# A pair stage in runs of three steps and expert down products one block later, straight-line on TensorE

## The chip, the cores and the metric

The kernel runs on one core of one Trainium2 chip. The metric is the device time of one execution in microseconds. Before the change three runs took 3999.72 to 4000.28 us, median 4000.16 us.

## The reference

The input x is 4 batches of 1024 tokens of 256 floats. Two residual layers follow each other, each on a layernorm of its input. The first is a ternary attention over 16 channels of rank 64, the second a block with a dense path and a sparse path of experts. Cut to what the change touches:

```python
# layer 1, on z = layernorm(x)
qz_u = (z @ u.T * SCALE).reshape(bsz, seq_len, C, R).transpose(0, 2, 1, 3)
qz_v = (z @ v.T * SCALE).reshape(bsz, seq_len, C, R).transpose(0, 2, 1, 3)
qh = sigmoid(einsum('bcsr,bctr->bcst', qz_u, qz_v))
qh_v1 = einsum('bcst,bctr->bcsr', qh, qz_v)
qh_v2 = einsum('bcst,bcsr->bctr', qh, qz_u)
x = x + (merge(qh_v1) @ u + merge(qh_v2) @ v) * SCALE
# layer 2, sparse path, on xt = layernorm(x): 8 experts, the 2 best of each token
g = silu(einsum('td,edh->eth', xt, ew1)) * einsum('td,edh->eth', xt, ew3)
eo = einsum('eth,ehd->ted', g, ew2)
moe_out = sum(topw[:, :, None] * take_along_axis(eo, topi[:, :, None], axis=1), axis=1)
```

Layer 2 also has softmax attention with 16 heads of 16 and a dense feed-forward of width 1024; neither is touched.

## The kernel before, in words

The stages follow each other: layernorm, factor records, **the pair stage** (`stage_pairs`, layer 1), layernorm, router, QKV, **the expert stage** (`stage_experts`), attention, its output product, the dense feed-forward with the gather of the expert rows. Products of full precision are made of three: high by high, high by low and low by high part.

**Pair stage.** Two channels make a pair, one in each half of the 64+64 rows. There are 8 pairs and 4 batches, so 32 turns, two to a loop pass. A turn has 32 steps. For step s, `f_step` (line 351) makes F, a 128x1024 piece of the scores of both channels, in 12 matmuls that run in concurrent pairs, each on 64 of the array's 128 rows; ScalarE makes the sigmoid of it (`sigmoid`, line 458, `f_ps` to `probs`); `msg_step` (line 362) multiplies it with the natural-order factors `nat`, in matmuls on all rows and 64 columns, and accumulates over 8 blocks into `acc`. In the order of TensorE, F of two steps stands ahead of the messages of the two steps before: 16 groups of two a turn.

```python
kind, blk, chunk = s // 16, s % 16 // 2, s % 2
```

So both chunks of a kind accumulate side by side, in two banks of `acc`, and finish together, after steps 15 and 31. ScalarE then rounds a finished accumulator to `msg_high` (`msg_split`, 453) and VectorE makes `msg_low` (`low`, 484). Next to the steps a turn has 12 jobs, each through one of two banks of `misc`: 4 `g_job` (374, 24 matmuls of 128x256 with their pair: the output product of the turn before, which VectorE adds to `total`, 511), 4 `p_job` (391, the projections of the next turn; 491 keeps them, 497 and 499 split them) and 4 `n_job` (400, transposes of the projections; 505 keeps them as `nat`). The tables `G_AT`, `P_AT`, `N_AT` say behind which group of two a job stands; it follows that group's messages, and 4 groups of 16 have none. A job waits until the job two before it has been read (`misc_read`, count - 1). One DMA of 1 MB a turn (line 309) loads the whole factor record `w`.

**Expert stage.** The rows are sorted by expert into 72 blocks of 128. For a block b TensorE turns the rows (`turn_rows`, T, 2 transposes, 1259), makes both up products (`up_rows`, U, 6 matmuls, 1269), turns the gate (`turn_gate`, G, 2 transposes, 1278) and makes the down product (`down_rows`, D, 6 matmuls, 1288). ScalarE and VectorE make the high and low part behind T (1327, 1376), silu and gate behind U (1332, 1382), high and low part behind G (1337, 1387); ScalarE copies D's result (1343). SyncE loads rows (1223) and stores results (1229). The weights are chosen by a number that TensorE's sequencer loads from `routing.expert` (`expert_of`, 1295). TensorE's program is a loop of 17 laps of four blocks, with its five loads at the head of each lap, and four blocks behind it; a block's order is T(b+2), U(b+1), G(b), D(b):

```python
owner = [expert_of(lap * LAP + i) for i in range(LAP + 1)]
```

## Time and profile before

| | |
|---|---|
| median of 3 runs | 4000.16 us |
| profiled execution, its own time | 3998.86 us |
| its span | 3997.4 us |
| TensorE busy | 3569.0 us, 89% |
| ScalarE / VectorE busy | 1753.2 us (44%) / 1404.4 us (35%) |
| mean granted TensorE clock | 0.943 of full |
| pair stage on TensorE | about 76 to 2365 us |
| expert stage on TensorE | 2585.7 to 3008.6 us |

Times are microseconds from the start of the span. PE is TensorE, PEld its weight load, PEldq the sequencer that issues both, ACT ScalarE, DVE VectorE, SPq SyncE's DMA queue. PEclk is the granted clock: 1.00 is 2.4 GHz, 0.50 is 1.2 GHz. A timeline row gives start, duration, engine, line, operation, output<-input, and in brackets the idle time before it and what ended it. Matmuls overlap in the array, so the distance from start to start says what one costs, and the duration does not. "issue" means that the engine waited for nothing that the profile shows.

### The profile page before, as it was taken

How to read it: one execution, taken by the hardware profiler on the slowest of the kernel's cores; microseconds unless marked ns; L12 is line 12 of the kernel's file. 1: busy time of each engine (PE TensorE's matmuls, PEld its weight loads, DVE VectorE, ACT ScalarE, POOL GpSimd, SP SyncE). 2: the span in 40 equal slices, each digit the busy share in tenths (PEclk: the TensorE clock that was granted, in tenths of full speed). 3: DMA queues.
4: the chain of work that ended last, by engine and by line, in shares of the span. 5: the costliest groups of instructions: out<-in, count | busy, mean ns of one | idle time of the engine just before them, and what ended most of it. 6: DMA issues, size and time to landing. Idle time of an engine off the chain costs nothing. (4 is left out here: it accounts for less than half of the span.)

```text
span 3997.4 us, 58289 instructions
## 1 busy us (share of the span) xinstructions
PE 3569.0 (89%) x20077; PEld 2097.5 (52%) x20078; DVE 1404.4 (35%) x3265; ACT 1753.2 (44%) x2520; POOL 254.5 (6%) x316
## 2 busy tenths in 40 slices
PE   4999999999999999999999976666667999998997
PEld 3555555555555555555555544444454555556886
DVE  4121212212122121221212134322226777777556
ACT  4444444444444444444444442322222655555433
POOL 0000000000000000000000003300001111113111
PEclk9999999999999999999999987777776999999998
DMA  6100001000001000001000015711114433334122
GB/s 249 46 12 12 22 12 43 11 22 12 12 22 33 22 11 12 22 12 43 12 14 20 12 59 197 265 45 45 45 41 77 79 65 63 60 61 134 48 68 73
DMA packets 133628, 210.77 MB, mean 53 GB/s; under 512 B 12144, under 2 KB 102160, under 8 KB 128016
## 3 DMA queue, kind: packets, MB, share of 16 engines
q1 hardware_dynamic: 125072, 182.12, 16.4%
q0 software_dynamic: 8320, 25.17, 1.9%
q8 instruction: 188, 3.08, 0.3%
q14 instruction: 48, 0.39, 0.0%
HBM read 129.38 MB, written 77.59 MB: 52 GB/s over the span
## 5 line engine op out<-in xcount | busy, mean ns | idle before, releaser
L458 ACT ACTIVATE probs<-f_ps 128x1024 f32<-128x1024 f32 x1026 | 994.4, 1021 | 1192.6 <-PE f_ps L351 1192.6
L362 PE MATMUL acc<-probs,nat 128*64 128x512 f32 x4096 | 992.6, 606 | 0.0
L362 PEld LDWEIGHTS acc<-probs,nat 128*64 128x64 f32 x4096 | 248.9, 136 | 476.0 <-issue 328.2
L351 PE MATMUL f_ps<-uv_high 64*128 64x512 f32 x2052 | 460.4, 445 | 5.6 <-issue 3.2
L902 ACT ACTIVATE att_probs<-att_st 128x1024 f32<-128x1024 f32 (+3 forms) x388 | 297.4, 812 | 269.4 <-PE att_st L831 269.1
L351 PE MATMUL f_ps<-uv_low,uv_high 64*128 64x512 f32 x2052 | 406.5, 393 | 0.0
L351 PE MATMUL f_ps<-uv_high,uv_low 64*128 64x512 f32 x2052 | 402.0, 388 | 0.0
L814 PE MATMUL att_s<-att_k_stack,att_q_stack 96*128 96x512 f32 x836 | 301.2, 410 | 42.0 <-DMA att_q_stack<-qk_low 22.3
L491 DVE TENSOR_SCALAR proj<-misc 128x512 f32<-128x512 f32 x132 | 91.2, 692 | 675.5 <-PE misc L391 675.5
L351 PEld LDWEIGHTS f_ps<-uv_high 64*128 64x128 f32 x2052 | 192.3, 184 | 219.2 <-ACT probs L458 106.3
L937 DVE CUSTOM_DVE_ANT_0 att_unused<-att_s,att_mask 128x128 bf16<-128x128 f32 (+3 forms) x554 | 254.8, 484 | 94.1 <-PE att_s L814 90.2
L511 DVE TENSOR_TENSOR total<-misc,total 128x512 f32<-128x512 f32 x132 | 91.3, 691 | 556.5 <-PE misc L374 556.5
L814 PEld LDWEIGHTS att_s<-att_k_stack,att_q_stack 96*128 96x128 f32 x836 | 151.7, 201 | 195.1 <-DVE att_top L937 85.5
L391 PE MATMUL misc<-z_high,w 128*128 (+1 forms) x528 | 200.4, 421 | 24.9 <-DMA w<-packed_factors 24.5
L505 DVE COPY nat<-misc 128x512 f32<-128x512 f32 x132 | 91.1, 691 | 365.9 <-PE misc L400 365.9
L374 PEld LDWEIGHTS misc<-w,msg_high 128*128 128x128 f32 x1056 | 162.6, 191 | 106.1 <-issue 103.8
L351 PEld LDWEIGHTS f_ps<-uv_high,uv_low 64*128 64x128 f32 x2052 | 194.0, 185 | 45.5
L374 PE MATMUL misc<-w,msg_high 128*128 128x256 f32 x1056 | 208.5, 296 | 1.4 <-DVE msg_low L484 1.4
L935 DVE TENSOR_REDUCE att_top<-att_s 128x1 f32<-128x512 f32 x282 | 193.7, 687 | 36.2 <-PE att_s L814 35.9
L351 PEld LDWEIGHTS f_ps<-uv_low,uv_high 64*128 64x128 f32 x2052 | 194.1, 186 | 21.9
L831 PE MATMUL att_st<-att_q_stack,att_k_stack 97*128 97x512 f32 (+2 forms) x776 | 205.2, 356 | 0.3 <-ACT att_probs L902 0.3
L391 PEld LDWEIGHTS misc<-z_high,w 128*128 128x128 f32 x528 | 100.2, 190 | 147.7 <-issue 104.9
(223 smaller groups left out, 4477.4 us busy)
## 6 DMA issues: line engine op xcount, KB each, us to landing
w<-packed_factors SPq DMA_DIRECT2D x34, 1024.0 KB, 4.8
sorted_rows<-zeros SPq DMA_DIRECT2D x72, 128.0 KB, 2.1
moe_rows<-sorted_rows SPq DMA_DIRECT2D x72, 128.0 KB, 2.0
sorted_out<-moe_res SPq DMA_DIRECT2D x72, 128.0 KB, 1.7
att_k_stack<-qk_high SPq DMA_DIRECT2D x36, 256.0 KB, 7.1
att_q_stack<-qk_high SPq DMA_DIRECT2D x72, 128.0 KB, 5.8
att_v_win<-v_aug SPq DMA_DIRECT2D x18, 512.0 KB, 9.7
packed_factors<-factor_records SPq DMA_DIRECT2D x8, 1024.0 KB, 9.5
```

Of the source, the lines that this page charges most:

```text
L351: last = nc.tensor.matmul(f_ps[:, s % 2, h, :], mine[part, kind, rows], other[part, 1 - kind, cols], start=(n == 0), stop=(n == 2))
L362: last = nc.tensor.matmul(acc[h * R:(h + 1) * R, chunk, :], nat[par][:, kind, blk, h * R:(h + 1) * R], probs[:, s % 4, h, :], start=(blk = ...
L374: last = nc.tensor.matmul(misc[:, g % 2, j * D:(j + 1) * D], lhs[:, kind, tok], w[slot][:, rhs, :], start=(n == 0), stop=(n == 5))
L391: last = nc.tensor.matmul(misc[:, p % 2, :], lhs, rhs, start=(n == 0), stop=(n == 5))
L458: nc.scalar.activation(probs[:, s % 4, :, :], f_ps[:, s % 2, :, :], ACT.Sigmoid).then_inc(probs_ready, 1)
L491: nc.vector.tensor_scalar(proj[:, which, chunk * CHUNK:(chunk + 1) * CHUNK], misc[:, p % 2, :], SCALE, None, ALU.mult).then_inc(misc_read, 1)
L511: nc.vector.tensor_tensor(part, misc[:, g % 2, :].rearrange("p (j d) -> p j d", j=2), part, ALU.add).then_inc(misc_read, 1)
L814: nc.tensor.matmul(s_ps[:, bank, 0:n], q_stack[slot][0:96, h, qb * P:(qb + 1) * P], k_stack[slot][0:96, h // 2, c * CHUNK:c * CHUNK + n], ...
L831: last = nc.tensor.matmul(st[:, u % 2, h, lo:CHUNK], k_stack[slot][0:97, pr, kb * P:(kb + 1) * P], q_stack[slot][0:97, 2 * pr + h, c * CHU ...
L902: nc.scalar.activation(probs[:, g % (AHEAD + 1), 2 * pr:2 * pr + 2, lo:CHUNK], st[:, u % 2, :, lo:CHUNK], ACT.Exp).then_inc(exp_ready, 1)
L935: nc.vector.reduce_max(acc, s_ps[:, bank, 0:n], AX.X).then_inc(max_done, 1)
L937: nc.vector.tensor_tensor_reduce(out=unused[:, bank, 0:n], in0=s_ps[:, bank, 0:n], in1=mask[:, CHUNK - n:], scale=1.0, scalar=BIG, op0=ALU ...
```

## The change

**Pair stage.** Each 8 steps become runs of 3, 3 and 2: 12 runs a turn. For n = 0 to 11, TensorE's order is F of run n+1, then a job (every run has one), then the messages of run n. The steps of one accumulator now follow each other (`place`), so `acc` is one bank, finished after steps 7, 15, 23 and 31, and each of the four groups waits at its start for `low` of the group before. `misc` is one bank too: a job waits for the reading of the job just before it. `f_ps` has three slots of two banks, `probs` two runs of three. VectorE's and ScalarE's orders follow. The record is loaded in two halves, each by its own DMA: `natural` after the four g jobs, `turned` after the four p jobs, a turn earlier than it is used.

**Expert stage.** D(b-1) takes D(b)'s place, the 72 blocks stand in a straight line with one load of an expert's number each, placed behind U, and ScalarE's `g_part(b+1)` comes ahead of `res_part(b)`.

```diff
+    GROUPS = STEPS // BLK
+    RUNS = [[g * BLK + i for i in run] for g in range(GROUPS) for run in ((0, 1, 2), (3, 4, 5), (6, 7))]
...
-        f_ps = ctx.enter_context(nc.psum_tensor("f_ps", [P, 2, 2, CHUNK], F32))
-        acc = ctx.enter_context(nc.psum_tensor("acc", [P, 2, CHUNK], F32))
-        misc = ctx.enter_context(nc.psum_tensor("misc", [P, 2, CHUNK], F32))
+        f_ps = ctx.enter_context(nc.psum_tensor("f_ps", [P, 3, 2, CHUNK], F32))
+        acc = ctx.enter_context(nc.psum_tensor("acc", [P, CHUNK], F32))
+        misc = ctx.enter_context(nc.psum_tensor("misc", [P, CHUNK], F32))
...
-        P_AT = {5: 0, 6: 1, 8: 2, 9: 3}
-        N_AT = {10: 0, 11: 1, 12: 2, 13: 3}
+        P_AT = {4: 0, 5: 1, 6: 2, 7: 3}
+        N_AT = {8: 0, 9: 1, 10: 2, 11: 3}
+
+        def place(s):
+
+            return s // 16, s % 8, s % 16 // 8
...
+            for slot in range(2):
+                load(slot, slot, 0, turned_in)
+                load(slot, slot, 1, natural_in)
...
-                    load_w(1 - par, turn + 1)
+                    load(1 - par, turn + 1, 1, natural_in)
+                    sp.wait_ge(misc_read, turn * JOBS + NEW + 8)
+                    load(par, turn + 2, 0, turned_in)
...
             def g_job(slot, g, count):
-                pe.wait_ge(misc_read, count - 1)
+                pe.wait_ge(misc_read, count)
...
+                    for n, run in enumerate(RUNS):
+                        ahead = n + 1 < len(RUNS)
+                        if not ahead:
                             pe.wait_ge(split_done, turn * 2 + 4)
...
+                        for s in RUNS[n + 1] if ahead else RUNS[0]:
+                            pe.wait_ge(probs_ready, (turn if ahead else turn + 1) * STEPS + sigmoid_of(s) + 1)
+                            f_step(par if ahead else 1 - par, s)
+                        if n in G_AT:
+                            if n == 0:
+                                pe.wait_ge(msg_low_ready, 2 + turn * GROUPS)
+                                pe.wait_ge(natural_in, 32 + turn * 16)
+                            g_job(1 - par, G_AT[n], base + G_AT[n])
...
+                        for s in run:
+                            msg_step(par, s, turn)
...
-                    for g in range(4):
+                    for g in range(3):
                         add_g(g, base + g)
+                    low(0, turn)
+                    add_g(3, base + 3)
                     keep_proj(0, base + 4)
                     keep_proj(1, base + 5)
+                    low(1, turn)
                     split(1 - par, 0, turn + 1, base + 6)
-                    low(0, turn)
-                    low(1, turn)
...
+            owner = [expert_of(b) for b in range(2)]
             pe.wait_ge(w_ready, E)
-            up_rows(0, 0, expert_of(0))
-            with pe.Fori(0, B // LAP - 1, 1) as lap:
-                owner = [expert_of(lap * LAP + i) for i in range(LAP + 1)]
-                for i in range(LAP):
-                    b = lap * LAP + i
-                    turn_rows(i + 2, b + 2)
-                    up_rows(i + 1, b + 1, owner[i + 1])
-                    turn_gate(i, b)
-                    down_rows(i, b, owner[i])
...
+            up_rows(0, 0, owner[0])
+
+
+            for b in range(B + 1):
                 if b + 2 < B:
-                    turn_rows(i + 2, b + 2)
+                    turn_rows(b + 2, b + 2)
                 if b + 1 < B:
-                    up_rows(i + 1, b + 1, owner[i + 1])
-                turn_gate(i, b)
-                down_rows(i, b, owner[i])
+                    up_rows(b + 1, b + 1, owner[b + 1])
+                if b + 2 < B:
+                    owner.append(expert_of(b + 2))
+                if b < B:
+                    turn_gate(b, b)
+                if b >= 1:
+                    down_rows(b - 1, b - 1, owner[b - 1])
```

The program's order on TensorE shows the pair stage's first group and run. Before, the first pass of the loop: F of two steps, their messages, then g_job 0 (`L374`); `waits` names the semaphores that a row waits for.

```order
L351 MATMUL f_ps<-uv_high,uv_low 128x512 x2
L429 ISA
L360 ISA [waits probs_ready,misc_read]
L362 MATMUL acc<-probs,nat 64x512 [waits msg_low_ready]
L362 MATMUL acc<-probs,nat 64x512
L360 REGISTER_ALU [waits probs_ready]
L362 MATMUL acc<-probs,nat 64x512 [waits msg_low_ready]
L362 MATMUL acc<-probs,nat 64x512
L368 REGISTER_ALU [waits msg_low_ready]
L374 MATMUL misc<-w,msg_high 128x256 [waits misc_read]
```

Now, at the same place, behind F of three steps (`L395` is g_job, `L383` the messages).

```order
L371 MATMUL f_ps<-uv_high,uv_low 128x512 x2
L447 ISA
L448 ISA [waits msg_low_ready]
L389 ISA [waits natural_in]
L395 MATMUL misc<-w,msg_high 128x256 [waits misc_read]
L395 MATMUL misc<-w,msg_high 128x256
L395 MATMUL misc<-w,msg_low 128x256
```

The job has moved between F and the messages, and its wait for `msg_low` stands one group of messages earlier.

The expert stage on TensorE, before: the gate's transposes and the down product of the same block, behind U (`L1269`).

```order
L1269 MATMUL moe_up<-moe_w_low,moe_z_high 128x512
L1269 MATMUL moe_up<-moe_w_high,moe_z_low 128x512
L1278 MATMUL moe_gate_t<-ident,moe_gate 128x128 [waits moe_gate_done]
L1278 MATMUL moe_gate_t<-ident,moe_gate 128x128
L1288 ISA [waits moe_res_done,moe_g_ready]
L1288 MATMUL moe_down<-moe_w_high,moe_g_high 128x256
```

Now, in every block of the straight line (`L1290` is U, `L1299` G, `L1309` D of the block before).

```order
L1290 MATMUL moe_up<-moe_w_low,moe_z_high 128x512
L1290 MATMUL moe_up<-moe_w_high,moe_z_low 128x512
L1316 TENSOR_LOAD routing_expert
L1316 ISA x2
L1299 MATMUL moe_gate_t<-ident,moe_gate 128x128 [waits moe_gate_done]
L1299 MATMUL moe_gate_t<-ident,moe_gate 128x128
L1309 ISA [waits moe_res_done,moe_g_ready]
L1309 MATMUL moe_down<-moe_w_high,moe_g_high 128x256
```

A load of an expert's number now stands in each block between U and G, and the `moe_g_ready` that D waits for belongs to the block before.

The order on VectorE in the pair stage, now, for the first part of a turn (`L503` is `low`, `L530` the addition of a g job, `L510` the keeping of a projection):

```order
L530 TENSOR_TENSOR total<-misc,total 128x512 [waits misc_ready]
L500 ISA
L503 SCALAR_TENSOR_TENSOR msg_low<-acc,msg_high 128x512 [waits msg_high_ready]
L528 REGISTER_ALU
L530 TENSOR_TENSOR total<-misc,total 128x512 [waits misc_ready]
L509 REGISTER_ALU
L510 TENSOR_SCALAR proj<-misc 128x512 [waits misc_ready]
```

`low` of the first accumulator stands between the third and the fourth addition; before, it stood behind the first split.

## Rows read from the trace of the kernel before

**Rows 1.** Windows, the two stages: stretch, length, busy PE, PEld, DVE, ACT, POOL, PEclk, DMA

```profile
90.00:2361.00 2271.00, 2262.98 (x13085) 1171.22 (x13086) 478.01 (x642) 1065.31 (x1155) 5.37 (x6) 1.00 0.06 21
2585.00:3009.00 424.00, 263.31 (x1148) 207.90 (x1148) 90.95 (x215) 94.34 (x286) 0.00 (x0) 0.79 0.14 42
```

**Rows 2.** Windows, a lap's last two blocks and the next lap's first

```profile
2814.00:2822.00 8.00, 5.29 (x32) 4.24 (x30) 2.55 (x6) 2.64 (x8) 0.00 (x0) 1.00 0.18 58
...
2827.00:2833.00 6.00, 4.84 (x16) 3.76 (x16) 1.27 (x3) 1.32 (x4) 0.00 (x0) 0.50 0.09 26
```

**Rows 3.** Timeline of TensorE in the pair stage, at the end and start of turns

```profile
1010.41 0.51 PE L351 MATMUL f_ps<-uv_high 64*128 64x512 f32 x2
...
1011.46 0.40 PE L351 MATMUL f_ps<-uv_low,uv_high 64*128 64x512 f32 x2
1011.70 0.39 PE L351 MATMUL f_ps<-uv_high,uv_low 64*128 64x512 f32 x2
1012.01 1.94 PE L362 MATMUL acc<-probs,nat 128*64 128x512 f32 x8
1013.88 0.50 PE L351 MATMUL f_ps<-uv_high 64*128 64x512 f32 x2
...
1017.33 0.51 PE L374 MATMUL misc<-w,msg_high 128*128 128x256 f32 x2
...
1018.51 0.40 PE L374 MATMUL misc<-w,msg_high 128*128 128x256 f32 x2
1018.75 0.28 PE L374 MATMUL misc<-w,msg_low 128*128 128x256 f32 x1
1018.96 0.50 PE L351 MATMUL f_ps<-uv_high 64*128 64x512 f32 x2
...
1088.03 0.51 PE L374 MATMUL misc<-w,msg_high 128*128 128x256 f32 x2
```

**Rows 4.** Timeline of the pair stage's end: last messages, their rounding, the last g jobs

```profile
2355.51 1.94 PE L362 MATMUL acc<-probs,nat 128*64 128x512 f32 x8
...
2356.76 1.34 ACT L453 ACTIVATE msg_high<-acc 128x512 fp32r<-128x512 f32 x2
...
2358.88 0.51 PE L374 MATMUL misc<-w,msg_high 128*128 128x256 f32 x2 [1.42 <-DVE msg_low L484]
```

**Rows 5.** Timeline of TensorE at the pair stage's start: transposes of the first projections

```profile
88.00 1.97 PE L400 MATMUL misc<-ident,proj 128*128 128x128 f32 x8 [1.50 <-DVE nat L505]
```

**Rows 6.** Timeline of one block of the expert stage, TensorE and one row of VectorE

```profile
2814.40 0.38 PE L1259 MATMUL moe_rows_t<-ident,moe_rows 128*128 128x128 f32 x2
...
2816.01 0.38 PE L1278 MATMUL moe_gate_t<-ident,moe_gate 128*128 128x128 f32 x2
...
2817.18 0.42 DVE L1387 TENSOR_TENSOR moe_g_low<-moe_gate_t,moe_g_high 128x256 fp32r<-128x256 f32 x1
...
2817.75 0.38 PE L1288 MATMUL moe_down<-moe_w_high,moe_g_high 128*128 x1 [1.35 <-DVE moe_g_low L1387]
2817.97 0.28 PE L1288 MATMUL moe_down<-moe_w_low,moe_g_high 128*128 x1
...
2818.56 0.38 PE L1259 MATMUL moe_rows_t<-ident,moe_rows 128*128 128x128 f32 x2
```

**Rows 7.** Timeline of TensorE: the first matmuls of two laps in succession

```profile
2802.90 0.66 PE L1259 MATMUL moe_rows_t<-ident,moe_rows 128*128 128x128 f32 x2 [3.86 <-issue]
...
2826.76 0.66 PE L1259 MATMUL moe_rows_t<-ident,moe_rows 128*128 128x128 f32 x2 [3.88 <-issue]
```

**Rows 8.** Line 1288 in the expert stage: count, busy, mean ns, idle before and releaser

```profile
L1288 PE MATMUL moe_down<-moe_w_high,moe_g_high 128*128 x144 | 53.0, 368 | 93.6 <-DVE moe_g_low L1387 93.6
```

**Rows 9.** Line 1295, loads of experts' numbers: ns min/median/max, first and last start

```profile
L1295 PEldq TENSOR_LOAD <-routing_expert x5: 298/306/311, 2822.8 to 2825.8; - x5
...
L1295 PEldq TENSOR_LOAD <-routing_expert x1: 322/322/322, 2586.3 to 2586.3; - x1
...
L1269 PE MATMUL moe_up<-moe_w_high,moe_z_low x144: 389/397/629, 2586.7 to 3003.4; 128*128 x144
```

More of the change, by code:

```diff
@@ L260, in stage_pairs @@
     NEW = 8
+    GROUPS = STEPS // BLK
+    RUNS = [[g * BLK + i for i in run] for g in range(GROUPS) for run in ((0, 1, 2), (3, 4, 5), (6, 7))]
+    RUN_OF = {s: (n, i) for n, run in enumerate(RUNS) for i, s in enumerate(run)}
     with ExitStack() as ctx:
@@ L350, in f_step @@
                         part = slice(h * R, (h + 1) * R)
-                        last = nc.tensor.matmul(f_ps[:, s % 2, h, :], mine[part, kind, rows],
+                        last = nc.tensor.matmul(f_ps[:, RUN_OF[s][1], h, :], mine[part, kind, rows],
                                                 other[part, 1 - kind, cols], start=(n == 0), stop=(n == 2))
@@ L355, in msg_step @@
             def msg_step(par, s, turn):
[L356 removed]
+                kind, blk, chunk = place(s)
+                n, i = RUN_OF[s]
                 pe.wait_ge(probs_ready, turn * STEPS + s + 1)
                 if blk == 0:
[L360 removed]
+                    pe.wait_ge(msg_low_ready, 2 + turn * GROUPS + s // BLK)
                 for h in range(2):
[L362 to L363 removed]
+                    last = nc.tensor.matmul(acc[h * R:(h + 1) * R, :], nat[par][:, kind, blk, h * R:(h + 1) * R],
+                                            probs[:, n % 2, i, h, :], start=(blk == 0), stop=(blk == BLK - 1))
                 if blk == BLK - 1:
@@ L390, in p_job @@
                             rhs = z[:, k, bass.ds((turn // pairs) % batches * seq + chunk * CHUNK, CHUNK)]
-                        last = nc.tensor.matmul(misc[:, p % 2, :], lhs, rhs, start=(n == 0), stop=(n == 5))
+                        last = nc.tensor.matmul(misc[:, :], lhs, rhs, start=(n == 0), stop=(n == 5))
                         n += 1
@@ L490, in keep_proj @@
                 dve.wait_ge(misc_ready, count + 1)
-                nc.vector.tensor_scalar(proj[:, which, chunk * CHUNK:(chunk + 1) * CHUNK], misc[:, p % 2, :], SCALE,
+                nc.vector.tensor_scalar(proj[:, which, chunk * CHUNK:(chunk + 1) * CHUNK], misc[:, :], SCALE,
                                         None, ALU.mult).then_inc(misc_read, 1)
@@ L536, in _ @@
                     split(1 - par, 1, turn + 1, base + 8)
-                    for q in range(4):
+                    keep_nat(1 - par, 0, base + 8)
+                    low(2, turn)
+                    for q in range(1, 4):
                         keep_nat(1 - par, q, base + 8 + q)
-                    low(2, turn)
                     low(3, turn)
```

125 lines of the change are left out of this document (54 added, 71 removed).

## The prediction

> **What bounds the kernel now.** I read the engines' busy shares first: TensorE's is 89%, the next 44%, so the windows by stage come next, for TensorE. The pair stage fills 2271 us; TensorE is busy for 2263 of them at a granted clock of 1.00, 2.4 GHz [rows 1]. ScalarE, the next, is busy for 1065, under half. Only fewer or cheaper TensorE instructions shorten this stage. The expert stage is another case: 424 us with TensorE busy for 263 and a mean clock of 0.79, and neither ScalarE nor VectorE busy for over 95 [rows 1]. There it is waits, and the clock that falls behind them.
>
> Then the timelines. In the pair stage F of two steps takes 1012.01 - 1010.41 = 1.60 us. Its pairs of matmuls follow at 0.235, so six cost 1.41, and 0.19 are left. The messages take 1013.88 - 1012.01 = 1.87, which is eight times 0.235: nothing left. A g job takes 1018.96 - 1017.33 = 1.63; its matmuls follow at 0.12 (two in 0.24), twelve are 1.44, and again 0.19 are left [rows 3]. So each stretch of F and each job costs 0.19 us beside its matmuls: the first and last matmul of it are late, where the array goes over to another shape (64 rows, 64 columns, whole). A turn is 1088.03 - 1017.33 = 70.7 us [rows 3].
>
> In the expert stage at full clock a block takes 2818.56 - 2814.40 = 4.16 us, 1.35 of it idle ahead of D, which waits for the low part of its own block's gate [rows 6]; all such waits add up to 93.6 us [rows 8]. A lap of four blocks takes 2826.76 - 2802.90 = 23.86 us, with an idle time of 3.9 at its head [rows 7], in which the five loads of experts' numbers run, from 2822.8 to 2825.8, 0.75 us from one to the next [rows 9]. Behind that gap the clock is at 0.50, 1.2 GHz, and in the lap's last two blocks at 1.00 [rows 2]. Four blocks of 4.16 would be 16.6; the other 7.2 us of a lap are the gap and the slow clock.
>
> **The change, part by part. Pair stage.** F's stretches fall from 16 to 12 a turn, the jobs stay 12, no matmul goes or comes. 4 x 0.19 = 0.76 us a turn, times 32: **-24 us**. The last step, from job straight to messages, is not in the trace. The nearest are F to messages and messages to job. I take it as these are, with the 0.19 on F and job alone. If entering the messages from the whole array cost 0.1 more, 12 x 32 x 0.1 = 38 us would turn the gain into a loss of 14. If each of the 8 switches that go (44 to 36) gave 0.15, it would be 38 us of gain.
>
> The new waits. (1) `misc` is one bank: a job needs the reading of the last by VectorE, one operation and two hand-overs. The nearest rows are a wait for such readings, 1.50 us [rows 5], and a chain of one operation on each of two engines, 1.5 us [rows 4]; one link of it is less, and I take 1.1. Between two jobs lie now messages (2 or 3 steps, 1.87 to 2.8) and F (1.6 to 2.3): at least 3.9, covered. On VectorE each `low` stands where its group has ended before the next job starts, so no reading is queued behind one. (2) `acc` is one bank: behind a group's last messages come the rounding, `low` and the next group's messages. At the stage's end the whole chain is seen bare: messages over at 2355.51 + 1.87 = 2357.38, first g job at 2358.88: 1.5 us [rows 4]. F of three steps is 3 x 1.41 / 2 + 0.19 = 2.3 us [rows 3]. Three times a turn that and a job besides cover the chain. The fourth time the g job itself waits for it, behind F of three alone, 2.3 us: covered, with 0.8 to spare. ScalarE, 0.92 us an operation on average [rows 1], has its three sigmoids done by then, since F, a job and two steps of messages take over 4.2. (3) `f_ps`: a slot is read a whole run before F writes it again. (4) The halves of `w` come earlier than needed; SyncE's second wait has nothing behind it that is due. Cost of the four: nothing; with the cover gone, (2) would cost 1.5 us each time.
>
> Not covered is what lies outside the turns. At the start 4 projections and 4 transposing jobs now alternate with their readings: six more waits of 1.1 us, and three quarters of the first load are waited for, where it was all of it: I estimate 1.5 us less. 6.6 - 1.5 = 5. At the end four g jobs with three waits between: +3. Together **+8 us**.
>
> **Expert stage.** D(b-1) waits for a part made a block ago: from G's start to the end of the low part are 2817.18 + 0.42 - 2816.01 = 1.6 us, against at least a D, a T and a U, 2.4 us, in between. The wait of 1.35 goes. What is late next? T and U need what was made a block before, SyncE's rows are asked for three blocks ahead, ScalarE and VectorE are busy for 94 / 72 = 1.3 us a block each [rows 1]. So TensorE alone: 4.16 - 1.35 = 2.81, less what the overlap of G with D's first load gives back (0.16) and D's late first matmul (0.22 where the next follow at 0.11, 0.10): 2.55 [rows 6].
>
> The load, 0.75 us each, is the unknown. Bounds: wholly hidden, 0; wholly bare, 72 x 0.75 = 54 us. Ahead of the first lap the second load started at 2586.3, while U's third matmul only started at 2586.7 [rows 9]: the sequencer had put all of U in the queue and worked beside it. At full clock, some four matmuls of 0.23 are in the queue then, 0.9 us: near 0.75 plus the issue of G. I take 0.05 a block: 2.6.
>
> With no gap of 3.9 us left the clock stays at 1.00, as it does in a lap's last two blocks [rows 2], though TensorE idles for 1.35 of 4.16 us there [rows 6]. 72 x 2.6 = 187; the first U and two blocks at the low clock and the last D with its own wait: 8. So 195 for 424: **-229 us**.
>
> The Trainium skill speaks against one load a block: DMA: Bandwidth & Descriptors, section Latency and other measured facts, gives a `tensor_load` a floor of about 600 ns and says that the compiler unrolls by four to amortize it, as the old lap does. If that floor were bare in every block, an estimate from that page is 43 us more than my sum.
>
> **Sum.** -24 + 8 - 229 = -245. The profiled execution took 3998.9, its median of three is 1.3 higher: 4000.2 - 245 = **3755 us**.
>
> **The rivals.** *A: the load is bare.* For it: the sequencer waits at semaphores of T and U and may not get ahead; the lap's head shows five of them quite bare. Against it: the load at 2586.3 beside a running U. Period 3.35: 3755 + 50 = 3805. *B: the pair stage gives nothing*, since going from a job to the messages costs what the lost stretches saved: 3755 + 24 = 3779, with the loss named above 3793. *C: the change is slower.* One bank of `misc` and VectorE's fixed order: if a reading came to stand behind a `low` whose group ends only after the next job, every job would wait for a run's messages. 12 x 32 jobs times 0.65 us are 250 us and bring it to 4005; it decides once a reading ends over 3.9 us behind its job. Against it: in the changed order of VectorE every `low` stands behind the reading of the job issued ahead of its group's last messages. *D: the straight line starves.* 72 blocks of 16 matmuls, until now a loop of four, must be fetched as new code; a stall of 1 us in a block would give 3755 + 72 = 3827. Against it: one pass of the pair stage's loop has 13085 / 16 = 818 matmul records and runs with TensorE 99.6% busy [rows 1]. By the Trainium skill, Runtime: NRT & Kernel Launch, section Instruction fetch mechanics, a straight line is streamed ahead and it is branches that stall, which gives D no time at all.
>
> **How the numbers follow.** My forecast, within 15 us: 0.62. A 0.18, B 0.13, C 0.02, D 0.05. Low end: block of 2.55 (-4) and 0.15 a switch (-14), 3738. High end: A with half of B, 3825, which leaves out C and D's worst. A measurement of this kernel tells 0.2%, 8 us, from no change. Every case but C is faster by far more: faster 0.97, same 0.01, slower 0.02.
>
> **What would show it.** Right: a turn of 69.9 us; 1.5 us from messages to the next `msg_low`, with no idle TensorE over 0.3 in a turn; expert blocks of 2.6 us at a clock of 1.00, and no wait for `moe_g_low`. Wrong: a gap between U and G of over 0.3 us (A); messages behind a job late by 0.1 or more (B); TensorE waiting for VectorE's `total`, `proj` or `nat` in every run (C); idle times by "issue" every few blocks (D). A turn above 70.7 or blocks above 3.5 would break the forecast.

## The result, and the profile after

The changed kernel takes 3730.28 us (median of four runs, 3729.06 to 3731.06); beside it the kernel before took 3999.94. The ratio is 0.9326, with a 95% interval of 0.931 to 0.9342. The forecast was 3755 with a low end of 3738: the right side, but 25 us too long, and 8 us below the range.

The two profiled executions have spans of 3997.4 and 3727.6, 269.8 us apart. Cut at the first and last matmul of each stage, they give a table that adds up. In it "last" is the start of the last such matmul.

| stretch on TensorE | before | after | change | forecast |
|---|---|---|---|---|
| start of the span to the first F | 89.9 | 98.4 | +8.5 | +5 |
| first F to last F | 2265.3 | 2212.1 | -53.2 | -24 |
| last F to last g job | 9.4 | 13.1 | +3.7 | +3 |
| to the first U | 221.1 | 218.1 | -3.0 | 0 |
| first U to last D | 422.7 | 184.5 | -238.2 | -229 |
| last D to the first `att_s` | 22.6 | 22.5 | -0.1 | 0 |
| first to last `att_s` (attention) | 559.7 | 571.6 | +11.9 | 0 |
| the rest | 406.7 | 407.3 | +0.6 | 0 |

Three lines carry the miss: the pair stage gave 29 us more than forecast, the expert stage 9 more, and attention, which the change does not touch, lost 12. The first line varies from kernel to kernel: in the eleven others with the new start, below, F begins at 95.0 to 99.0, in the three others with the old start at 90.0 to 91.5.

The windows of the two stages after, columns as in [rows 1]; the middle one is the low clock at the expert stage's start:

```profile
98.00:2310.00 2212.00, 2209.40 (x13059) 1188.56 (x13059) 473.24 (x639) 1057.35 (x1153) 5.37 (x6) 1.00 0.06 21
2541.00:2545.00 4.00, 3.27 (x9) 2.59 (x10) 0.85 (x3) 0.55 (x2) 0.00 (x0) 0.50 0.02 6
2545.00:2727.00 182.00, 181.44 (x1141) 159.33 (x1140) 83.93 (x214) 96.38 (x286) 0.00 (x0) 1.00 0.32 99
```

TensorE idles for 0.6 us in 182 of the expert stage, at a clock of 1.00, where it had been busy for 263 of 424 at 0.79. At the start 1.2 GHz lasts about 4 us, behind TensorE's long idle time ahead of the stage.

The timeline of TensorE in a turn after, which answers to [rows 3] (L371 is F, L395 a g job, L383 the messages):

```profile
1000.24 0.50 PE L371 MATMUL f_ps<-uv_high 64*128 64x512 f32 x2
...
1002.50 0.50 PE L395 MATMUL misc<-w,msg_high 128*128 128x256 f32 x2
...
1004.12 2.79 PE L383 MATMUL acc<-probs,nat 128*64 128x512 f32 x12
1006.84 0.50 PE L371 MATMUL f_ps<-uv_high 64*128 64x512 f32 x2
...
1008.43 0.50 PE L395 MATMUL misc<-w,msg_high 128*128 128x256 f32 x2
...
1016.65 1.94 PE L383 MATMUL acc<-probs,nat 128*64 128x512 f32 x8
1018.52 0.50 PE L371 MATMUL f_ps<-uv_high 64*128 64x512 f32 x2
...
1069.33 0.50 PE L371 MATMUL f_ps<-uv_high 64*128 64x512 f32 x2
```

A turn is 1069.33 - 1000.24 = 69.1 us; 69.9 was forecast. F of three steps takes 2.26 and of two 1.59, the g job 1.62, and the messages behind it 2.72: no idle time in brackets, and nothing extra on the way from job to messages. What [rows 3] could not show stands in the two rows of messages. Two steps take 1018.52 - 1016.65 = 1.87 and three 1006.84 - 1004.12 = 2.72. The third step costs 0.85, not 0.94: its four matmuls take 0.213 each, and of the 1.87 of two steps 0.17 belong to no matmul. The same holds for F: a third step costs 2.26 - 1.59 = 0.67, so 0.25 of the 1.59 of two steps is fixed, where I had taken 0.19. (A step of F is 6 matmuls, in three pairs, and a g job is 12; the description of the kernel before says twice as many.)

The waits that one bank of `misc` brought, from TensorE's timeline at the pair stage's start, then at its end:

```profile
80.27 0.80 PE L412 MATMUL misc<-z_high,w 128*128 128x512 f32 x1 [0.78 <-DVE proj L510]
...
91.41 0.66 PE L421 MATMUL misc<-ident,proj 128*128 128x128 f32 x4 [0.78 <-DVE proj L510]
94.00 0.66 PE L421 MATMUL misc<-ident,proj 128*128 128x128 f32 x4 [1.93 <-DVE nat L524]
...
98.39 0.80 PE L371 MATMUL f_ps<-uv_high 64*128 64x512 f32 x2
...
2314.78 0.50 PE L395 MATMUL misc<-w,msg_high 128*128 128x256 f32 x2 [1.42 <-DVE msg_low L503]
2317.25 0.51 PE L395 MATMUL misc<-w,msg_high 128*128 128x256 f32 x2 [0.78 <-DVE total L530]
```

One reading costs 0.78 us where it is bare (1.1 was taken). The `msg_low` wait of 1.42 is that of [rows 4]. These waits occur at the two ends alone; within the turns there are none.

Two blocks of the expert stage on TensorE after, at G (L1299) and the first matmul of D (L1309), which answer to [rows 6], and the line of the loads, which answers to [rows 9]:

```profile
2649.86 0.36 PE L1309 MATMUL moe_down<-moe_w_high,moe_g_high 128*128 x1
...
2652.02 0.39 PE L1290 MATMUL moe_up<-moe_w_high,moe_z_low 128*128 x1
2652.26 0.38 PE L1299 MATMUL moe_gate_t<-ident,moe_gate 128*128 128x128 f32 x2
2652.39 0.36 PE L1309 MATMUL moe_down<-moe_w_high,moe_g_high 128*128 x1
```

```profile
L1316 PEldq TENSOR_LOAD <-routing_expert x72: 296/301/497, 2538.7 to 2718.5; - x72
```

A block is 2652.39 - 2649.86 = 2.53 us. U's last matmul to G is 0.24, the pitch of any two of them: the load that stands between them does not show. The wait of 93.6 us for `moe_g_low` [rows 8] is gone.

The stage that grew: TensorE's waits in attention (us in all, times, longest), before and then after.

```profile
PE att_s L814 <- issue: 18.6, 3, 6.7
```

```profile
PE att_s L835 <- issue: 24.2, 3, 8.5
...
PE att_st L852 <- issue: 7.0, 3, 2.5
```

Attention is a loop of four passes on TensorE, with three branches between them, and the idle times lie there: 18.6 us before, 31.2 after.

### The profile page after: what moved, and what is told of

Same layout as the page of the kernel before. It is cut to its first block and busy times, and to the rows that moved or that the text cites. A ratio compares the mean times of both kernels' runs of the same rounds, so it can differ in the third digit from the quotient of the medians.

```text
span 3727.6 us, 58233 instructions
## 1 busy us (share of the span) xinstructions
PE 3445.5 (92%) x20083; PEld 2071.6 (56%) x20083; DVE 1394.6 (37%) x3265; ACT 1750.7 (47%) x2521; POOL 254.8 (7%) x316
## 5 line engine op out<-in xcount | busy, mean ns | idle before, releaser
L479 ACT ACTIVATE probs<-f_ps 128x1024 f32<-128x1024 f32 x1027 | 982.6, 1026 | 958.0 <-PE f_ps L371 958.0
L383 PE MATMUL acc<-probs,nat 128*64 128x512 f32 x4096 | 963.6, 602 | 0.0
L383 PEld LDWEIGHTS acc<-probs,nat 128*64 128x64 f32 x4096 | 259.7, 136 | 450.7 <-issue 390.3
L371 PE MATMUL f_ps<-uv_high 64*128 64x512 f32 x2054 | 447.0, 431 | 2.6 <-issue 1.8
L371 PE MATMUL f_ps<-uv_low,uv_high 64*128 64x512 f32 x2054 | 405.3, 390 | 0.0
L371 PE MATMUL f_ps<-uv_high,uv_low 64*128 64x512 f32 x2054 | 404.0, 389 | 0.0
L371 PEld LDWEIGHTS f_ps<-uv_high 64*128 64x128 f32 x2054 | 193.2, 184 | 343.3 <-issue 269.1
L510 DVE TENSOR_SCALAR proj<-misc 128x512 f32<-128x512 f32 x132 | 91.3, 692 | 572.8 <-PE misc L412 572.8
L530 DVE TENSOR_TENSOR total<-misc,total 128x512 f32<-128x512 f32 x132 | 91.3, 692 | 533.3 <-PE misc L395 533.3
L371 PEld LDWEIGHTS f_ps<-uv_high,uv_low 64*128 64x128 f32 x2054 | 194.7, 185 | 44.0
L395 PE MATMUL misc<-w,msg_high 128*128 128x256 f32 x1056 | 207.4, 295 | 3.8 <-DVE total L530 2.3
L371 PEld LDWEIGHTS f_ps<-uv_low,uv_high 64*128 64x128 f32 x2054 | 194.5, 186 | 26.3
L395 PEld LDWEIGHTS misc<-w,msg_high 128*128 128x128 f32 x1056 | 161.1, 189 | 50.8 <-issue 45.5
L503 DVE SCALAR_TENSOR_TENSOR msg_low<-acc,msg_high 128x512 fp32r<-128x512 f32 x128 | 88.5, 691 | 237.5 <-ACT msg_high L473 237.5
```

What stands on the lines that cost most here:

```text
L371: last = nc.tensor.matmul(f_ps[:, RUN_OF[s][1], h, :], mine[part, kind, rows], other[part, 1 - kind, cols], start=(n == 0), stop=(n == 2))
L383: last = nc.tensor.matmul(acc[h * R:(h + 1) * R, :], nat[par][:, kind, blk, h * R:(h + 1) * R], probs[:, n % 2, i, h, :], start=(blk == 0) ...
L395: last = nc.tensor.matmul(misc[:, j * D:(j + 1) * D], lhs[:, kind, tok], w[slot][:, rhs, :], start=(n == 0), stop=(n == 5))
L479: nc.scalar.activation(probs[:, n % 2, i, :, :], f_ps[:, i, :, :], ACT.Sigmoid).then_inc(probs_ready, 1)
L510: nc.vector.tensor_scalar(proj[:, which, chunk * CHUNK:(chunk + 1) * CHUNK], misc[:, :], SCALE, None, ALU.mult).then_inc(misc_read, 1)
```

## The experiments

Sixteen kernels ran, each with three timed rounds beside the kernel before, in four groups. The kernel before had medians of 4001.28, 3997.99, 4002.84 and 4000.95 in them. Stage lengths are those of the table above, read from each kernel's trace.

### Halves of the change: `pair_only`, `expert_only`

The stage's functions were swapped, nothing else.

> The changed kernel's pair stage with the old expert stage. Theory (each stretch of messages costs about 0.17 us beside its matmuls, as F and the job do about 0.2, and a turn has 4 fewer of each): a turn of 69.1 us, the pair stage about 41 us shorter with its longer start, and the kernel about 41 us faster than before, 3959, as long as the later stages keep their times. Rival (the prediction's pricing: only F's stretches have a fixed cost, and the rest of the gain seen in the two traces comes from elsewhere, as from the expert stage or the transfers): a turn of 69.9 and 16 us in all, 3984.

> The old pair stage with the changed kernel's expert stage. Theory (the two parts add up, and the expert stage is TensorE alone at full clock): blocks of 2.55 us, the expert stage 238 us shorter, and attention changed by 0 to +13 us by its three stalls at the loop's ends: 3762 to 3775. Rival (the expert stage also profits from what the new pair stage leaves behind, such as SyncE's order or earlier loads): blocks above 2.6 or a later start, 3780 or more.

`pair_only` took 3957.54 us, ratio 0.9886 (0.987 to 0.9903): 44 us off, with first to last F at 2211.2. The forecast's pricing falls: the pair stage alone gives what the table says. `expert_only` took 3772.8, ratio 0.943 (0.9414 to 0.9446), with an expert stage of 184.8 and attention at 571.2: 228 us off. The halves add up to 272, against 270 for both. `expert_only` also shows that attention's loss comes with the expert half; in `pair_only` attention takes 560.7. It is the straight line of that half that brings it: of the two kernels that split the half, below, the one with the straight line alone has 569.4 and the one with the later D alone 560.4.

### Why the pair stage gave twice the forecast: `twos`, `job_last`

```diff
-    RUNS = [[g * BLK + i for i in run] for g in range(GROUPS) for run in ((0, 1, 2), (3, 4, 5), (6, 7))]
+    RUNS = [[g * BLK + i for i in run] for g in range(GROUPS) for run in ((0, 1), (2, 3), (4, 5), (6, 7))]
```

VectorE's order is fitted to the groups of two: three of its four `low` come later. All else is the changed kernel.

> The changed kernel with 16 groups of two steps a turn in place of 12 runs, the job still between F and the messages, all else as it is. Theory (the gain of the pair stage is the number of stretches alone, 0.2 for one of F and 0.17 for one of messages): a turn of 70.7 us again, as in the kernel before, and some 50 us slower than the changed kernel: 3781. Rival (part of the gain is the job's new place or the order of the steps): a turn of 69.6 to 70.3, 3745 to 3770.

```diff
                         for s in RUNS[n + 1] if ahead else RUNS[0]:
...
                             f_step(par if ahead else 1 - par, s)
+                        if n == 0:
+                            pe.wait_ge(misc_read, base)
+                        for s in run:
+                            msg_step(par, s, turn)
                         if n in G_AT:
...
-                        for s in run:
-                            msg_step(par, s, turn)
```

> The changed kernel with the job behind the messages of its run, where it stood before the change, and the runs of three kept. Theory (a switch costs nearly the same into and out of every kind of stretch, so the place of the job does not count): 3730, within 5 us. Rival (a switch from the job straight to the messages is the cheap one, and the job's place carries part of the gain): a turn longer by 0.1 us at each of 12 jobs, 1.2 us, 38 in all: 3768.

`twos` took 3786.86, 57 us more than the changed kernel, with 2268.7 from first to last F: the 2265.3 of the kernel before are back, and 3 more, though every other part of the change is in place. From 16 groups to 12 runs the stage loses 2268.7 - 2212.1 = 56.6 us. That is 56.6 / 32 / 8 = 0.22 us for each of the eight stretches that go in a turn, four of F and four of messages. A part is idle time by issue ahead of F, 8.0 us in the stage of `twos` and 1.8 in the changed kernel; without it, 0.20. `job_last` took 3729.02 and 2210.2, within 2 us of the changed kernel: the job's place is worth nothing, and a switch from the whole array to the messages is neither dearer nor cheaper than the others. So the gain is that of the longer runs.

### What the expert stage's gain is made of: `late_looped`, `straight_same`

`late_looped` keeps the loop of laps with its loads (now six) at the head, and takes only the later D and ScalarE's new order:

```diff
             with pe.Fori(0, B // LAP - 1, 1) as lap:
-                owner = [expert_of(lap * LAP + i) for i in range(LAP + 1)]
+                owner = [expert_of(lap * LAP + i) for i in range(LAP + 2)]
...
-                    turn_rows(i + 2, b + 2)
-                    up_rows(i + 1, b + 1, owner[i + 1])
-                    turn_gate(i, b)
+                    turn_rows(i + 3, b + 3)
+                    up_rows(i + 2, b + 2, owner[i + 2])
+                    turn_gate(i + 1, b + 1)
                     down_rows(i, b, owner[i])
```

> The kernel before with D one block later and ScalarE's new order, but the loop of laps of four kept, with its loads (now six) at the head of the lap. Theory (the gap of some 4 to 4.6 us at the head stays and the low clock behind it too; only the wait of 1.35 goes where the clock is full): a lap of about 20.5 us in place of 23.86, some 60 us off: 3940. Rival (the late D alone is the gain, since with TensorE always fed the clock stays up): a lap of 15 us, 160 us off: 3840.

`straight_same` takes only the straight line, with D(b) in its old place:

```diff
-            with pe.Fori(0, B // LAP - 1, 1) as lap:
-                owner = [expert_of(lap * LAP + i) for i in range(LAP + 1)]
+            owner = [expert_of(b) for b in range(2)]
...
+            for b in range(B):
...
+                if b + 2 < B:
+                    owner.append(expert_of(b + 2))
+                turn_gate(b, b)
+                down_rows(b, b, owner[b])
```

> The kernel before with the 72 blocks in a straight line and one load in each, but D still of its own block behind its gate. Theory (no gap at the head, so the clock stays at full although TensorE idles for 1.35 us of each block): blocks of 4.16 us, 307 us in place of 423, 116 us off: 3884. Rival 1 (the load adds to the wait in each block): blocks of 4.9, 60 us off: 3940. Rival 2 (idling a third of the time drops the clock): blocks over 5.5 and no gain.

`straight_same` took 3891.18 (ratio 0.9731, 0.9714 to 0.9747), expert stage 300.0. Its blocks on TensorE:

```profile
2700.76 0.38 PE L1288 MATMUL moe_down<-moe_w_high,moe_g_high 128*128 x1 [1.35 <-DVE moe_g_low L1380]
...
2704.93 0.38 PE L1288 MATMUL moe_down<-moe_w_high,moe_g_high 128*128 x1 [1.35 <-DVE moe_g_low L1380]
```

and a window of most of its stage:

```profile
2600.00:2890.00 290.00, 192.75 (x1100) 155.56 (x1100) 87.29 (x206) 91.23 (x277) 0.52 (x1) 1.00 0.20 62
```

4.17 us a block with the old wait of 1.35, the load hidden, and a clock of 1.00 in a stretch of 290 us in which TensorE is busy for two thirds: the theory holds, and both of its rivals fall. That the kernel is 7 us above the expected 3884 is attention's loss.

`late_looped` took 3851.61 (0.9626, 0.961 to 0.9642), expert stage 277.0, 146 us shorter. I had expected 60 and given 160 to the rival. Its starts of T (L1259), one row for each block of a lap, then the next lap; behind them its windows:

```profile
2796.22 0.41 PE L1259 MATMUL moe_rows_t<-ident,moe_rows 128*128 128x128 f32 x2 [3.49 <-issue]
...
2799.82 0.63 PE L1259 MATMUL moe_rows_t<-ident,moe_rows 128*128 128x128 f32 x2
...
2802.98 0.38 PE L1259 MATMUL moe_rows_t<-ident,moe_rows 128*128 128x128 f32 x2
...
2805.52 0.38 PE L1259 MATMUL moe_rows_t<-ident,moe_rows 128*128 128x128 f32 x2
...
2811.71 0.66 PE L1259 MATMUL moe_rows_t<-ident,moe_rows 128*128 128x128 f32 x2 [3.49 <-issue]
```

```profile
2796.00:2802.00 6.00, 5.78 (x24) 4.98 (x25) 1.70 (x4) 1.84 (x5) 0.00 (x0) 0.72 0.06 20
2802.00:2808.00 6.00, 6.00 (x41) 5.33 (x39) 2.62 (x7) 3.29 (x10) 0.00 (x0) 1.00 0.28 90
```

A lap is 15.49 us in place of 23.86 [rows 7], although its gap is nearly as long as before. Its first block takes 3.60 us, its second 3.16, its third 2.54, and its fourth 2.70 up to the gap: the granted clock is back at 1.00 within 6 us, where in the lap before it was still 0.50 there [rows 2]. In the old lap every block had its own idle time ahead of D behind the gap; here TensorE works without a pause. So the waits ahead of D were dear twice, by themselves and by the clock that stayed low: of the 146 us they make 93.6 themselves [rows 8], and 47 are TensorE's busy time, which falls from 263 us [rows 1] to 216 for the same 1148 matmuls:

```profile
2586.00:2863.00 277.00, 216.26 (x1148) 183.93 (x1147) 85.07 (x214) 97.63 (x285) 0.00 (x0) 0.88 0.21 64
```

The mean granted clock of the stage is 0.88 where it had been 0.79. Alone the later D gives 146 us and the straight line 123; together they give 238 and not 268, since both shorten the same slow stretch.

### How much cover a load has: `loads2`, `loads3`

```diff
                     owner.append(expert_of(b + 2))
+                    expert_of(b + 2)
```

(twice in `loads3`; the additional numbers are not used).

> The changed kernel with every load of an expert's number made three times over in each block. Theory (one load with its register work, 0.75 us by the old lap's head, is hidden behind the queue of matmuls, and some 0.9 us of cover is all there is): three take 2.2 us, of which about 1.2 to 1.4 stick out in each of 72 blocks, 85 to 100 us slower, with a clock that falls in part behind the gaps: 3815 to 3850. Rival (the sequencer runs ahead by more than four matmuls, so two more loads stay hidden too): 3730 to 3740.

> The changed kernel with every load of an expert's number made twice. With three the expert stage took 66.7 us more, 0.93 a block, where two more loads are 1.5 us of work for the sequencer. Theory (the sequencer has a fixed cover and the rest sticks out): one load more costs 0.93 - 0.75 = 0.18 us a block, 13 us in the stage. Rival (every load but the first costs the same): 0.46 a block, 33 us.

`loads3` took 3783.99, expert stage 251.5, 67 us longer, 0.93 a block, at a clock of 1.00. `loads2` took 3730.66, expert stage 195.4, 10.9 longer, 0.15 a block. The kernels' own times grow by less, 54 and 0.4 us, mostly since attention takes 560.3 and 563.0 in them in place of 571.6 (the reason comes below); so the stage's length is what tells here. Of `loads3`, TensorE at two successive G:

```profile
2643.70 0.43 PE L1299 MATMUL moe_gate_t<-ident,moe_gate 128*128 128x128 f32 x2 [0.55 <-issue]
...
2647.27 0.43 PE L1299 MATMUL moe_gate_t<-ident,moe_gate 128*128 128x128 f32 x2 [0.71 <-issue]
```

From one load more to two the block grows by 0.78 us, what a load costs bare at the old lap's head, 0.75 [rows 9]; from none more to one by 0.15 alone. So two loads, 1.5 us, stick out by 0.15 and the cover is about 1.35 us, not the 0.9 I had worked out. A single load is covered with 0.6 to spare. For `loads3` I was wrong by the same error; for `loads2`, set after it, the fixed cover gave 13 us for the stage, and 11 were measured.

### The ends of the pair stage: `ends`

The eight jobs at the start go to `f_ps`, `acc` and `misc`, a bank each, and the last four g jobs to banks of `f_ps`:

```diff
+        def first(j):
+            return f_ps[:, j // 2, j % 2, :] if j < 6 else (acc[:, :] if j == 6 else misc[:, :])
+        def last_bank(g):
+            return f_ps[:, g // 2, g % 2, :]
...
-                g_job(1, g, TURNS * JOBS + NEW + g)
+                g_job(1, g, None, last_bank(g))
```

> The changed kernel with the jobs at the pair stage's start and the last four g jobs each in a bank of its own (f_ps and acc are free then) in place of one bank of misc for all. Theory (the +8.5 of the start and the +2.5 of the end are the waits for VectorE's reading of the one bank, with the slow clock behind them): 8 to 11 us faster, 3719 to 3722. Rival (the start waits for the halves of the load, whatever the banks): 3727 to 3730.

`ends` took 3714.61, 15.7 us less than the changed kernel. Its first F on TensorE:

```profile
88.41 0.50 PE L379 MATMUL f_ps<-uv_high 64*128 64x512 f32 x2 [1.27 <-DVE uv_low L534]
```

F begins at 88.4 in place of 98.4, and the rival falls. The seven waits of the changed kernel's start add up to 6.6 us, and 1.3 are left here. The other 5 are mostly work that was slow: the four projections take 91.41 - 76.56 = 14.8 us in the changed kernel, four waits of 0.78 among them, and 8.4 in this one, where the distance from matmul to matmul falls from 0.43 to 0.23 us during the third. In the changed kernel it is 0.43 in all four projections, and again in the first F. Its windows over the first three projections and around the first F:

```profile
76.00:88.00 12.00, 9.08 (x19) 5.77 (x20) 4.00 (x5) 0.00 (x0) 0.00 (x0) 1.00 1.06 386
97.00:101.00 4.00, 3.66 (x16) 2.84 (x18) 0.98 (x2) 0.87 (x1) 0.00 (x0) 0.50 0.81 268
```

In the second the granted clock is 0.50, 1.2 GHz, and F's pairs follow at 0.43. The first reads 1.00, but its matmuls of 512 columns follow at 0.43 as well; I go by the distance, so that this is an inference from it and not a reading of the clock.

The end gives 3.1 more, 10.0 in place of 13.1 from the last F to the last g job. The other 0.6 of the +3.7 is no wait: an n job, 0.59 us, now stands between the last F and the last messages. The profiled executions are 10.8 us apart and the medians 15.7, with some 6 us of uncertainty on each side, so the expected 8 to 11 is not refuted. The causes of the +8.5 and the +3.7 are shown.

### Attention: `pad64`, `padatt16`, `padatt32`, `padatt64`, `att_straight`, `att_both`

`pad64` puts 64 `pe.sem_inc(idle, 1)` ahead of the expert stage's wait for its weights; the three `padatt` put 16, 32 or 64 of them ahead of attention's first wait:

```diff
             pe.sem_inc(o_ready, O_READY0)
+            for _ in range(16):
+                pe.sem_inc(idle, 1)
             pe.wait_ge(qk_in[0], 144)
```

> The changed kernel with 64 more small instructions (increments of a semaphore that nobody waits for) on TensorE ahead of the expert stage, where TensorE waits anyway. It only shifts the place of what follows in the program. Theory (how long the stalls at attention's branches are depends on where the branch and its target lie in the fetched program): their sum moves by several us, most of it the 7.0 ahead of line 852: 3720 to 3737. Rival (the stalls come from the loop's work, not from its place): 3730 within 1 us and the same three idle times.

> The changed kernel with 16 increments of a semaphore that nobody waits for at the head of TensorE's attention stage, where it waits 22 us for a DMA anyway. Theory (the stalls at attention's branches depend on where the loop stands in the program): from the first to the last matmul of att_s somewhere from 559 to 572 us, and not the 571.6 of the changed kernel in all three of this and its two sisters. Rival (what runs ahead of the stage, or the loads' traffic, sets them): 571 to 572 in all three.

> The same with 32 increments. Theory: 559 to 572 us for attention, by the loop's place; since 64 increments ahead of the expert stage gave 559.6, at least one of this and the 64 here is under 563. Rival: 571 to 572.

> The same with 64 increments, which put attention's loop where 64 increments ahead of the expert stage had put it. Theory (place alone): 559.6 us for attention within 1.5, and the kernel 12 us faster than the changed one, 3718. Rival (the start of the expert stage that was held up there did it): 571 to 572 us, 3730.

| kernel | time | attention |
|---|---|---|
| changed kernel | 3730.28 | 571.6 |
| `pad64` | 3727.42 | 559.6 |
| `padatt16` | 3717.73 | 559.7 |
| `padatt32` | 3716.68 | 558.6 |
| `padatt64` | 3718.89 | 559.1 |

`pad64` was badly placed: TensorE did not wait for free there, and the first U came 9 us later, which used up the gain. The three `padatt` stand behind everything that the change touches, in a wait for a DMA that hardly changes (21.6 to 22.8 us from the last D to the first `att_s`, against 22.5). 16 instructions that compute nothing make the kernel 12 us faster. In `padatt16` TensorE's idle time at the branches is near that of the kernel before:

```profile
PE att_s L836 <- issue: 19.4, 3, 6.9
```

So the loss is neither the new stages' work nor their traffic; it is the place at which attention's loop came to stand in TensorE's program. `ends` (571.9), `job_last` (569.9) and `twos` (575.8) stand badly too, `loads2` (563.0) and `loads3` (560.3) stand better.

The second question is whether it is the branch. The loop was written out on TensorE, then on VectorE too:

```diff
-            with pe.Fori(0, TURNS // SLOTS, 1) as lap:
+            for lap in range(TURNS // SLOTS):
...
-            with dve.Fori(0, TURNS // SLOTS, 1) as lap:
+            for lap in range(TURNS // SLOTS):
```

> The changed kernel with TensorE's loop of four passes in the attention stage written out as a straight line. Theory (the three idle times by issue of attention, 24.2 and 7.0 us in all, are the fetch behind the loop's branch): they go, with the low clock behind them, and the kernel is 30 to 40 us faster: 3690 to 3700. Rival (what stalls there is something else, as the queue of a wait that the profile does not show, or straight code of this kind stalls as well): 3720 to 3740, with the idle times in other places.

> The changed kernel with the attention stage's loop of four passes written out on TensorE and on VectorE too. Theory (with TensorE's loop alone written out, 12.5 us of waits for VectorE's maxima and their turning appeared, since VectorE's own loop stalls at its branch as well): these go, and it is 10 to 12 us faster than with TensorE's alone: 3701 to 3704. Rival (those waits are VectorE's work, which stood behind TensorE's stalls): 3712 again.

With TensorE's alone it was 3712.61, attention 557.1: TensorE's idle times by issue are gone, but attention is only 14.5 us shorter and the kernel 18, less than the theory's 30 to 40. In their place TensorE waits for VectorE (first row), and VectorE has idle times at its own three branches (second row, VectorE's waits):

```profile
PE att_s L835 <- DVE att_top L956: 12.5, 4, 4.3
```

```profile
DVE att_top L956 <- issue: 14.8, 3, 5.1
```

With both straight it was 3688.27, where 3701 to 3704 were expected; attention is 532.4, 39 us under the changed kernel, and both rows are gone. 31.2 of the 39 are the idle time. The rest is TensorE's busy time, which falls by 8 us for the same matmuls, at a higher mean clock (the changed kernel, then `att_both`):

```profile
2749.00:3320.00 571.00, 532.39 (x3159) 298.00 (x3158) 427.80 (x1420) 308.28 (x418) 81.21 (x128) 0.93 0.39 65
2744.00:3276.00 532.00, 524.57 (x3164) 294.94 (x3163) 426.73 (x1420) 307.94 (x419) 81.23 (x128) 0.96 0.42 69
```

What TensorE waits for at a branch can be seen too. The first of the changed kernel's three, and from the DMA view of the window 2912.3 to 2920.6 inside it the instruction queue (packets, MB, share of 16 engines):

```profile
2920.69 0.79 PE L835 MATMUL att_s<-att_k_stack,att_q_stack 96*128 96x512 f32 x1 [8.47 <-issue]
q8 instruction: 2, 0.03, 3.3%
```

Two blocks of instructions, 16 KB each, come in that idle time. In `att_both` one comes from 2912 to 2936, and TensorE has no idle time by issue there. The view does not tell which engine a block is for. So code is fetched in the idle time at a branch, as far as the trace can tell; why it takes 8.5 us in one place and 6.9 in another the runs do not show. The loads of attention's operands run beside it (the DMA engines are busy for half of the window), and their share in it was not separated.

### Both together: `best`

> Both together: jobs at the ends of the pair stage in banks of their own, attention's loop written out on TensorE and VectorE. Theory: the two gains add up, 3730 - 27 - 9 = 3694. Rival (one of the two gives nothing): 3703 to 3722.

3674.49 us, ratio to the kernel before 0.9185 (0.917 to 0.92): 56 us faster than the changed kernel, where the single gains, 15.7 and 42.0, add up to 57.7. So they add up, as expected; the 3694 was 20 too long, as 27 and 9 had been put in for them.

## Why the prediction was wrong in size

- **Pair stage, -24 forecast, -53 measured: the step that failed.** It was "the messages take 1.87, which is eight times 0.235: nothing left". 0.235 is F's distance from pair to pair; the messages are matmuls of another shape, 0.213 each, and each stretch of them costs 0.17 more. So eight stretches go a turn, not four, at 0.20 to 0.22 each (`twos` against the changed kernel). The messages' four make 4 x 0.17 x 32 = 22 us; F's four make 4 x 0.25 x 32 = 32 instead of 24. I had named this side as a bound, 0.15 for each of the eight switches, and it was still too low; with 0.22 the term is -56 and the sum 3723. The trace before could have shown it. A row merges a stretch, but a window that begins inside one begins with the pair that is still running. The stretch that begins at 1012.01 in [rows 3], in windows from 1012.7, 1013.2 and 1013.6:

```profile
1012.49 1.46 PE L362 MATMUL acc<-probs,nat 128*64 128x512 f32 x6
...
1012.92 1.03 PE L362 MATMUL acc<-probs,nat 128*64 128x512 f32 x4
...
1013.35 0.60 PE L362 MATMUL acc<-probs,nat 128*64 128x512 f32 x2
```

The eight come as four pairs, 0.43 apart inside, but 0.48 behind the first and 0.53 from the last to F. The second step of the two begins at 1012.92 with its own wait for `probs_ready`, and the distance is 0.43 there too: it is the change to another stretch that costs, and not the wait.
- **Job to messages costs nothing extra: right** (1.62 for the job and 2.72 for the messages; `job_last`). Rival B falls.
- **`acc`, `misc` and VectorE's order, no cost within the turns: right.** TensorE waits for none of them between the ends. Rival C falls.
- **Start and end, +8 forecast, +12 measured.** The single wait was smaller than I took, 0.78 against 1.1. Missing was the slow work: all four projections and the first F go at 0.43 us from matmul to matmul (`ends`). Over all kernels the new start costs 4 to 9 us more than the old one, so that its miss, 3.5, is within its spread.
- **Expert stage, -229 forecast, -238 measured.** The mechanism was right: the wait of 1.35 gone, load hidden, clock at 1.00, a block of 2.53 against 2.6, which makes 5 of the 9 us. The 8 us for its ends were too much, as the low clock lasts 4 us only. Rival A falls: the load never shows, and with a second one in every block only 0.15 does. The Trainium skill, DMA: Bandwidth & Descriptors, section Latency and other measured facts, gives a `tensor_load` a floor of about 600 ns and says that the compiler unrolls by four to amortize it; here the load itself takes 0.30 us in the row of line 1316, and one for each block costs the path nothing, so the measurement decides.
- **Rival D, the straight line starves: it does not.** There is no idle time by issue in 72 straight blocks. But fetching did cost time in a place where I had not looked: +12 us in attention, an untouched stage. The runs show that this is the loop's place and its branches. The Trainium skill, Runtime: NRT & Kernel Launch, section Instruction fetch mechanics, says that a taken branch whose target is outside the pages held must first fetch it, and that kernels prefer full unrolling for this reason; the trace agrees (three stalls of up to 8.5 us, none once the loops are straight). I had used that section only for the stage that lost its branches and not for the loops that kept theirs behind it.
- **Between the pair stage and the first U, -3.0, is left open.** In the other kernels, `pad64` apart, it is 217 to 220 whichever half of the change they have, so it looks like spread.

By size: -29 (pair stage, 22 of it the messages), -9 (expert stage), -3 (open), +4 (ends), +12 (attention) make the 25 us. The attention term hid part of the miss: that the total is only 25 off is in part luck.

## What to carry to other kernels

A stretch of one matmul shape has a price of entry that its own pitch hides: take the pitch, the distance from one start to the next, from inside a stretch of that very shape, not from its length divided by its count, see whether it is that of one matmul or of a pair, and then count every kind of stretch that the change removes. Where TensorE idles a little in every block behind a gap, the idle time costs twice, since the clock stays low; take the waits out first. After lengthening a program, look at the loops behind it that nobody touched: their stalls move with their place, and writing out a loop of few long passes, on every engine that has it, can be worth more than the change.

## What the runs showed of the hardware

- Where stretches of 64-row, 64-column and whole-array matmuls follow each other, each costs about 0.2 us beside its matmuls at 2.4 GHz: 0.17 for messages and 0.25 for F in the changed kernel, 0.20 to 0.22 on average by `twos`, and a job moved to another neighbour changes nothing. What in the change of shape takes the time no run shows.
- Idle time at a loop's branch depends on where the loop stands: 31.2 us in three branches of the changed kernel, 19.4 with 16 small instructions ahead. VectorE has such stalls too, 14.8 us in three, which were hidden behind TensorE's. In such an idle time of 8.5 us two blocks of instructions of 16 KB come in. Why one place is worse than another no run shows.
- TensorE's sequencer covers about 1.35 us of loads and register work behind queued matmuls in an expert block.
- Behind a gap of 3.5 us, with TensorE then working without a pause, the granted clock was 0.72 in the next 6 us and 1.00 in the 6 behind. Behind one of 3.9, with an idle time in every block, it was 0.50 for over 6 us. In blocks of 4.17 us with TensorE idle for 1.35 of each it stayed at 1.00 for 290 us, once it was there.
- At the pair stage's start the profile reads a granted clock of 1.00 from 76 to 88 us, while matmuls of 512 columns follow at 0.43 us, as they do at 0.50; where a clock matters, compare it with the distance from start to start.
